# A two-layer graph network on eight cores: paired loads, a split first value product, and a new order of the work

### What is the reference?

```python
def layer0(x, adjacency, Wq, Wk, Wv):
    q = einsum('bnd,ed->bne', x, Wq); k = einsum('bnd,ed->bne', x, Wk); v = einsum('bnd,ed->bne', x, Wv)
    rel = einsum('bnd,bmd->bnm', q, k)
    rel = adjacency.T[None, :, :] * rel
    rel = rel / norm(rel, axis=2, keepdims=True)
    return einsum('bnm,bmd->bnd', rel, v)

def layer1(x, w_qkv, w_proj, b_proj, ln_gamma, ln_beta, attn_mask):   # 8 heads of 32
    q, k, v = split(x @ w_qkv)
    attn = where(attn_mask == 0, -inf, einsum('bhnd,bhmd->bhnm', q, k) * 32 ** -0.5)
    o = einsum('bhnm,bhmd->bhnd', softmax(attn), v)            # back to (b, n, d)
    o = o @ w_proj + b_proj
    return o + (layernorm(o) * ln_gamma + ln_beta)

# x: (64, 128, 256) float32, adj: (128, 128) float32
x = layernorm(x + layer0(x, adj, Wq, Wk, Wv))
x = layernorm(x + layer1(x, w_qkv, w_proj, b_proj, ln_gamma, ln_beta, adj))
```

### What does the change do?

The loads of xT 0 and of wv0T, two each with rows of 1 KB, become two loads xw0 with rows of 2 KB, each with one half of the contraction of both. adj is loaded in the same transfer as xT 1. Six warm-ups run in place of seven, and the two fillers are gone: half of pair 0's values (`first_values(0)`) stands in their place, the other half behind the first projection. ScalarE copies both halves of M, GpSimd rounds M, ScalarE rounds xT 2 and xT 3, VectorE splits xT 1 and copies u. GpSimd rounds wv1 and wproj. The bias is split on GpSimd, from a loaded array of 33 rows, instead of on VectorE. All the engines' lists are in a new order, with other banks. The first two stores change places.

```diff
-    WARM_UP = 7
-    FILL = 2
+    WARM_UP = 6
...
         w0_sb = sb("w0_sb", [128, C, 2 * D])
-        wv0T_sb = sb("wv0T_sb", [128, C, D])
+        xw0_sb = sb("xw0_sb", [128, C, S * N + D])
+        wv0T_sb = xw0_sb[:, :, S * N:S * N + D]
         wqkv_sb = sb("wqkv_sb", [128, C, 3 * D])
         wproj_sb = sb("wproj_sb", [128, C, D])
-        adj_sb = sb("adj_sb", [N, N])
-        bias_rows = sb("bias_rows", [2, D])
-        bias_hi2 = sb("bias_hi2", [2, D], f32r)
+        xT1_adj_sb = sb("xT1_adj_sb", [128, C * S * N + N])
+        adj_sb = xT1_adj_sb[:, C * S * N:C * S * N + N]
+        bias_rows = sb("bias_rows", [33, 2, S * D])
+        bias_hi = sb("bias_hi", [33, S * D], f32r)
         bias_split = sb("bias_split", [128, S, D], f32r)
-        minus_ones = sb("minus_ones", [128, N], f32r)
+        bias_signs = sb("bias_signs", [128, N], f32r)
...
-        xT_sb = sb_pairs("xT_sb", [128, C, S, N])
+        xT_sb = [xw0_sb[:, :, 0:S * N].rearrange("p c (s n) -> p c s n", s=S),
+                 xT1_adj_sb[:, 0:C * S * N].rearrange("p (c s n) -> p c s n", c=C, s=S)]
+        xT_sb += [sb(f"xT_sb{p}", [128, C, S, N]) for p in range(2, PAIRS)]
...
-            def load_xT(p):
-                load(xT_sb[p][:], f"xT{p}", xT_loaded[p])
-
             for c in range(C):
                 load(w0_sb[:, c], f"w0_{c}", wqk0_loaded[c])
             for c in range(C):
-                load(xT_sb[0][:, c], f"xT0_{c}", xT0_loaded[c])
-            for c in range(C):
-                load(wv0T_sb[:, c], f"wv0T_{c}", wv0T_loaded[c])
-            load_xT(1)
-            load(adj_sb[:], "adj", adj_loaded)
-            load_xT(2)
+                load(xw0_sb[:, c], f"xw0_{c}", xw0_loaded[c])
+            load(xT1_adj_sb[:], "xT1_adj", xT_loaded[1])
+            load(xT_sb[2][:], "xT2", xT_loaded[2])
             load_x(0)
             load(wqkv_sb[:], "w_qkv", wqkv_loaded)
-            load_xT(3)
+            load(xT_sb[3][:], "xT3", xT_loaded[3])
...
-                nc.gpsimd.memset(minus_ones[:].bitcast(fp32), -1.0).then_inc(pool_consts, 1)
+                nc.gpsimd.memset(bias_signs[:].bitcast(fp32), 1.0).then_inc(pool_consts, 1)
                 nc.gpsimd.memset(bias_split[:].rearrange("p s d -> p (s d)").bitcast(fp32), 0.0).then_inc(pool_consts, 1)
                 pool.wait_ge(pool_consts, 6)
+                nc.gpsimd.memset(bias_signs[0:1].bitcast(fp32), -1.0).then_inc(pool_consts, 1)
                 nc.gpsimd.affine_select(out=ident[:], in_=ident[:], compare_op=ALU.not_equal, fill=1.0, base=0,
                                         pattern=[[-1, 128]], channel_multiplier=1).then_inc(ident_ready, 1)
+
+            def split_bias_hi():
+                pool.wait_ge(bias_loaded, DMA)
+                rounded(bias_hi[:], bias_rows[:, 0]).then_inc(bias_hi_done, 1)
+
+            def split_bias_lo():
+
+                pool.wait_ge(bias_hi_done, 1)
+                pool.wait_ge(pool_consts, 7)
+                remainder(flat3(bias_split[0:33]), bias_rows[:, 1], bias_hi[:]).then_inc(bias_split_done, 1)
 
             def split_wv0_lo():
                 pool.wait_ge(wv0_hi_done, 1)
                 remainder(wv0_lo[:], wv0T_sb[:], wv0_hi[:]).then_inc(wv0_lo_done, 1)
 
-            def split_xT_hi(p):
-                pool.wait_ge(xT_loaded[p], DMA)
-                rounded(xT_hi[p][:], xT_sb[p][:]).then_inc(xT_hi_done[p], 1)
+            def split_m_hi():
+                for a in range(C):
+                    pool.wait_ge(m_taken[a], 1)
+                rounded(m_hi[:], m_sb[:]).then_inc(m_hi_done, 1)
...
+            def split_wv1_hi():
+                pool.wait_ge(wqkv_loaded, DMA)
+                rounded(wv1_hi[:], wqkv_sb[:, :, 2 * D:3 * D]).then_inc(wv1_hi_done, 1)
+
             def split_wv1_lo():
                 pool.wait_ge(wv1_hi_done, 1)
                 remainder(wv1_lo[:], wqkv_sb[:, :, 2 * D:3 * D], wv1_hi[:]).then_inc(wv1_lo_done, 1)
 
+            def split_wp_hi():
+                pool.wait_ge(wproj_loaded, DMA)
+                rounded(wproj_hi[:], wproj_sb[:]).then_inc(wproj_hi_done, 1)
...
-            constants(); split_xT_lo(1); split_xT_hi(2); split_wv0_lo(); relation_norm(0); x1_deviation(0)
-            split_xT_hi(3); relation_norm(1); split_xT_lo(3); relation_norm(2); x1_deviation(1); x1_deviation(2)
-            split_wv1_lo(); add_beta(0); add_beta(1); split_wp_lo(); relation_norm(3); normalise(0, 3); add_beta(2)
-            normalise(0, 1); x1_deviation(3); normalise(0, 2); normalise(0, 0); normalise(1, 0); normalise(1, 1)
-            normalise(1, 3); normalise(2, 1); normalise(1, 2); normalise(2, 0); normalise(2, 2); normalise(2, 3)
-            o_deviation(0, 0); o_deviation(0, 1); add_beta(3); normalise(3, 2); normalise(3, 1); y1_deviation(0, 0)
-            o_deviation(1, 0); o_deviation(1, 1); normalise(3, 0); normalise(3, 3); y1_deviation(1, 0)
-            y1_deviation(0, 1); o_deviation(2, 0); o_deviation(2, 1); y1_deviation(1, 1); y1_deviation(2, 0)
-            o_deviation(3, 0); y1_deviation(2, 1); o_deviation(3, 1); y1_deviation(3, 0); y1_deviation(3, 1)
+            split_m_hi(); split_xT_lo(2); constants(); split_wv0_lo(); relation_norm(0); split_xT_lo(3)
+            relation_norm(1); x1_deviation(0); split_wv1_hi(); split_bias_hi(); split_wp_hi(); relation_norm(2)
+            x1_deviation(1); x1_deviation(2); add_beta(0); relation_norm(3); add_beta(1); split_wv1_lo()
+            split_bias_lo(); normalise(0, 0); normalise(0, 3); x1_deviation(3); add_beta(2); normalise(0, 1)
+            normalise(1, 3); normalise(0, 2); normalise(1, 0); normalise(1, 2); normalise(1, 1); split_wp_lo()
+            normalise(2, 0); normalise(2, 1); add_beta(3); normalise(2, 3); normalise(2, 2); o_deviation(0, 1)
+            o_deviation(0, 0); normalise(3, 1); normalise(3, 0); y1_deviation(0, 1); o_deviation(1, 0)
+            o_deviation(1, 1); normalise(3, 2); normalise(3, 3); y1_deviation(0, 0); y1_deviation(1, 0)
+            o_deviation(2, 0); o_deviation(2, 1); y1_deviation(1, 1); y1_deviation(2, 0); o_deviation(3, 0)
+            y1_deviation(2, 1); o_deviation(3, 1); y1_deviation(3, 0); y1_deviation(3, 1)
...
-            def split_wv1_hi():
-                scalar.wait_ge(wqkv_loaded, DMA)
-                nc.scalar.copy(wv1_hi[:], wqkv_sb[:, :, 2 * D:3 * D]).then_inc(wv1_hi_done, 1)
-
-            def split_wp_hi():
-                scalar.wait_ge(wproj_loaded, DMA)
-                nc.scalar.copy(wproj_hi[:], wproj_sb[:]).then_inc(wproj_hi_done, 1)
+            def split_xT_hi(p):
+                scalar.wait_ge(xT_loaded[p], DMA)
+                nc.scalar.copy(xT_hi[p][:], xT_sb[p][:]).then_inc(xT_hi_done[p], 1)
...
+            def take_v0_first(s):
+                scalar.wait_ge(v0_first_made, 1)
+                nc.scalar.copy(v0_sb[0][:, s], bank[v0_first_bank[s]][:, 0:D]).then_inc(v0_first_taken[s], 1)
...
-            take_m(1); take_u(0); take_v0(0); take_u(1); sum_squares(0); take_u(2); take_v0(1); split_wqk_hi()
...
+            take_m(0); take_m(1); split_xT_hi(2); take_v0_first(0); split_xT_hi(3); take_v0_first(1); sum_squares(0)
+            split_wqk_hi(); sum_squares(1); take_v0(1); take_v0(2); split_x1T_hi(0); sum_squares(2); take_u(3)
+            take_queries(0); take_keys(0); split_x1T_hi(1); split_x1T_hi(2); sum_squares(3); exps(0, 1); exps(0, 0)
+            take_queries(1); take_keys(1); exps(0, 3); exps(0, 2); exps(1, 3); take_values(0); exps(1, 2)
+            take_queries(2); exps(1, 1); split_x1T_hi(3); exps(1, 0); take_pT(0, 3); take_pT(0, 0); exps(2, 1)
+            take_pT(0, 2); exps(2, 3); exps(2, 0); split_oT_hi(0); take_pT(1, 1); exps(2, 2); take_pT(1, 0)
+            take_pT(1, 2); exps(3, 0); split_oT_hi(1); exps(3, 1); take_pT(2, 0); take_pT(2, 1); take_values(2)
+            take_pT(2, 3); take_pT(2, 2); exps(3, 2); split_oT_hi(2); exps(3, 3); make_x2(0, 1); take_pT(3, 0)
...
-            def take_m(a):
-                dve.wait_ge(m_made[a], 1)
-                nc.vector.tensor_copy(m_sb[:, a], bank[m_bank[a]][:, 0:D]).then_inc(m_taken[a], 1)
...
-            def split_bias():
-
-                dve.wait_ge(bias_loaded, DMA)
-                nc.vector.tensor_copy(bias_hi2[:], bias_rows[:]).then_inc(bias_hi_done, 1)
-                dve.wait_ge(bias_hi_done, 1)
-                dve.wait_ge(ident_ready, 1)
-                for s in range(S):
-                    last = nc.vector.scalar_tensor_tensor(bias_split[0:2, s], bias_hi2[:].bitcast(fp32), ident[0:2, 1:2],
-                                                          bias_rows[:], ALU.mult, ALU.subtract)
-                last.then_inc(bias_split_done, 1)
-
             def split_wv0_hi():
                 for c in range(C):
-                    dve.wait_ge(wv0T_loaded[c], DMA)
+                    dve.wait_ge(xw0_loaded[c], DMA)
                 nc.vector.tensor_copy(wv0_hi[:], wv0T_sb[:]).then_inc(wv0_hi_done, 1)
-
-            def split_m_hi():
-                for a in range(C):
```

(144 more changed lines are left out.)

91 lines of the change are left out of this document (23 added, 68 removed).

### What does the profiler show before the change?

One profiled execution on the slowest core, in us unless ns is written; L12 is line 12 of the kernel. 1 busy time (PEld: TensorE's weight loads), 2 busy tenths in 40 slices (PEclk: granted clock), 3 DMA queues, 4 the chain that ended last, 5 costly groups with the idle time before them and its releaser, 6 DMA issues.

```text
span 80.2 us, 2054 instructions; the slowest of 8 cores (79.7 to 80.2 us)
## 1 busy us (share of the span) xinstructions
PE 70.1 (87%) x690; PEld 62.7 (78%) x690; DVE 63.6 (79%) x264; ACT 51.1 (64%) x193; POOL 47.1 (59%) x68
## 2 busy tenths in 40 slices
PE   4999997999999999999999999999999999666000
PEld 1475897999989999998999999889899898544000
DVE  1002199475969879998999999969999999999970
ACT  6001140505970483999999999999799995585300
POOL 6100085325392709974928458596679896797750
PEclk9999999999999999999999999999999999999995
DMA  1887999950000000000000000000000001014113
GB/s 16 294 151 206 284 330 299 342 204 8 0 0 0 0 0 12 4 0 0 0 0 8 0 0 0 4 12 0 0 0 4 8 0 65 0 53 141 68 65 131
DMA packets 3614, 5.43 MB, mean 68 GB/s; under 512 B 402, under 2 KB 2068, under 8 KB 3604
## 3 DMA queue, kind: packets, MB, share of 16 engines
q1 hardware_dynamic: 3604, 5.31, 21.8%
HBM read 4.26 MB, written 1.05 MB: 66 GB/s over the span
## 4 chain that ended last, share of the span: by engine, by line
PE 51%; DVE 21%; DMA 8%; POOL 7%; issue 6%; SPq 3%; POOLq 1%; DVEq 0%
PE bank L703 29%; DMA xT_sb<-packed 8%; POOL rstd L337 6%; PE bank L858 6%; DVE act L654 5%; PE bank L807 5%; DVE bank L618 4%; DVE stats_sb L573 4%; PE bank L866 3%; PE bank L693 3%; SPq L250 3%; PE bank L817 2%; POOL offset L357 2%; DVE m_lo L473 1%; DVE act L638 1%
## 5 line engine op out<-in xcount | busy, mean ns | idle before, releaser
L436 ACT ACTIVATE prob<-bank,nmax 128x128 f32<-128x128 f32 x64 | 23.2, 430 | 0.1
L369 POOL TENSOR_TENSOR prob<-prob,rinv 128x512 f32<-128x512 f32 x16 | 17.0, 1076 | 6.4 <-DVE rinv L624 6.4
L618 DVE CUSTOM_DVE_ANT_0 bank<-bank,mask_sb 128x128 f32<-128x128 f32 x64 | 16.3, 321 | 1.1 <-PE bank L858 1.0
L436 ACT ACTIVATION_READ_ACCUMULATOR prob<-bank,nmax 128x1 f32 x64 | 16.9, 268 | 0.0
L337 POOL TENSOR_TENSOR rstd<-mean_var,mhalf_c 128x1 f32<-128x1 f32 (+1 forms) x20 | 11.5, 581 | 8.9 <-DVE mean_var L556 5.8
L618 DVE DVE_READ_ACCUMULATOR2_ANT nmax<- 128x1 f32 x64 | 8.9, 139 | 0.0
L866 PE MATMUL bank<-ident,prob 128*128 128x128 f32 x64 | 8.6, 276 | 0.1
L443 ACT COPY prob<-bank 128x512 f32<-128x512 f32 x14 | 7.7, 610 | 0.9 <-PE bank L866 0.9
L866 PEld LDWEIGHTS bank<-ident,prob 128*128 128x128 f32 x64 | 7.0, 141 | 0.8 <-issue 0.3
L295 POOL TENSOR_TENSOR xT_lo<-xT_sb,xT_hi 128x512 fp32r<-128x512 f32 x2 | 2.6, 1322 | 8.0 <-DVE xT_hi L518 8.0
L703 PE MATMUL bank<-x1T_hi,wqk_hi 128*128 128x256 f32 x32 | 6.9, 296 | 0.0
(11 more groups left out here) (108 smaller groups left out, 192.0 us busy)
## 6 DMA issues: line engine op xcount, KB each, us to landing
act<-packed SPq DMA_DIRECT2D x4, 256.0 KB, 8.9
out<-act SPq DMA_DIRECT2D x8, 128.0 KB, 1.9
xT_sb<-packed SPq DMA_DIRECT2D x3, 256.0 KB, 6.6
wqkv_sb<-packed SPq DMA_DIRECT2D x1, 768.0 KB, 8.5
w_sb<-packed SPq DMA_DIRECT2D x2, 256.0 KB, 3.1
xT_sb<-packed SPq DMA_DIRECT2D x2, 128.0 KB, 4.1
wv0T_sb<-packed SPq DMA_DIRECT2D x2, 128.0 KB, 5.4
vectors<-packed SPq DMA_DIRECT2D x1, 256.0 KB, 9.4
```

Source lines behind the costliest of these rows:

```text
L369: nc.gpsimd.tensor_tensor(prob[p][:, r], prob[p][:, r], rinv[p][:, r].unsqueeze(2).to_broadcast([N, J, N]), ALU.mult).then_inc(prob_by_poo ...
L436: last = nc.scalar.activation(prob[p][:, r, j], bank[score_bank[p][r]][:, j * N:(j + 1) * N], ACT.Exp, bias=nmax[p][:, r, j:j + 1], scale= ...
L618: last = nc.vector.tensor_tensor_reduce(out=score, in0=score, in1=mask_sb[:], scale=1.0, scalar=LARGEST, op0=ALU.add, op1=ALU.min, accum_o ...
```

### How long did it take before?

| what | value |
|---|---|
| time, median of 3 runs | 81.58 us |
| the profiled execution's own time | 82.0 us |
| its span, slowest core (core 3) | 80.2 us |
| spans of the eight cores | 79.7 to 80.2 us |
| busy, TensorE / VectorE / ScalarE / GpSimd | 70.1 / 63.6 / 51.1 / 47.1 us |
| share of the chain that ended last: TensorE / VectorE / DMA / GpSimd | 51% / 21% / 8% / 7% |
| busy from 55 to 60 us: TensorE / VectorE / ScalarE / GpSimd | 5.00 / 5.00 / 4.60 / 3.01 us |
| TensorE busy from 65 to 68 us, from 68 to 72 us | 2.88 us of 3, 2.44 us of 4 |
| busy from 72 to 76 us: TensorE / VectorE / ScalarE / GpSimd | 1.53 / 4.00 / 1.81 / 3.03 us |
| VectorE's bias split | 28.48 to 29.66 us |

### Did it help?

The edit cost 4.2% of the run time.

| | before | after |
|---|---|---|
| median of 5 runs | 81.76 us | 85.57 us |
| ratio after / before, 95% interval | | 1.042 [1.037, 1.048] |
| the profiled execution's own time | 82.0 us | 85.68 us |
| spans of the eight cores | 79.7 to 80.2 us | 80.7 to 83.9 us |
| second projection (u 1) starts, median of the cores | 12.50 us | 11.18 us |

In some executions the cores of one die show a lower granted clock and take longer (88.89 and 88.36 us before, 90.11 us after), so every ratio with an interval leaves such executions out; without them the medians are 81.58 and 85.22 us.

The account below looks back on a forecast made before the run. TensorE's chain bounds the kernel, with the start held by loads and M's splitting: 12.79 - 10.3 - 0.87 = 1.6 us at best, less 0.3 for small waits, likeliest 80.3 us, range 79.2 to 81.4.

Parts of the forecast that it names:

- The stretch behind the start has the same matmuls: From 12.79 to about 67 us TensorE has no gap worth naming, so the kernel ends earlier by the start's gain.
- xT 1 about 1.3 us earlier: Loads at the start: 2 KB rows and adj behind xT 1 bring it about 1.3 us earlier; m_lo ends near 10.1.
- Half the values in the wait for M's copies: TensorE's start: M ends near 6.8 us, half the first values fills until 7.7, second projection can start at 10.3.
- 0.3 us for small waits: Taken off the gain for new small waits, as GpSimd gets more splitting in front of its norms.
- The tail is VectorE's: End of the kernel: VectorE bounds the tail, 5.0 us busy in every 5.
- The way to the other side: GpSimd's splits delay x1 or score banks free late; TensorE stands 2 us more than gained: 82.3 us; slower chance 0.05.

### Why was the prediction wrong?

The forecast was 80.3 us, a gain of 1.3; the change cost about 3.6 us, 1.042 [1.037, 1.048] times the kernel before. The main cause is in the new lists of the engines, not in the loads: with the loads, the halved values and the six warm-ups alone on the kernel before, the one execution with all cores at full clock took 81.51 us (81.57 at best for the kernel before), and on one chip the cores at full clock ended at 78.7 to 80.2 us (78.7 to 80.0 before). The largest single piece is a collision of VectorE with GpSimd near 11 us, worth 1.5 us on each core that has it, and the rest mostly a series of smaller waits of TensorE for VectorE.

**"The stretch behind the start has the same matmuls", so what is gained before 12.8 us is gained at the end.** This is the step that failed. The sum treated TensorE's full stretch as work that shifts as a block. It is full only while VectorE and GpSimd deliver in time, and the change put other work in front of what TensorE waits for. VectorE rounds wv0 (0.41 us before, with GpSimd idle beside it) just ahead of its copies of u, and GpSimd starts its splitting of xT 2, and behind it the constants, in the same tenths of a microsecond. Where GpSimd came first the rounding took 2.42 us on most cores, and TensorE stood still 1.24 us, its weight loads 1.4, for u 0. With the constants moved to GpSimd's start the rounding took at most 1.52 us and TensorE's wait on such a core was 0.33. With the rounding on ScalarE the wait was gone: from the second projection to the first scores all eight cores took 18.4 to 18.5 us, as against 19.9 to 20.0 on the cores of the changed kernel that had the full collision, and the kernel took 84.78 us in place of 86.00 on the same chip (1.023 [1.014, 1.032] times the kernel before). In one execution of the changed kernel the cores whose rounding took 0.42 us ended at 80.9 to 81.8 us and those with 2.42 at 82.7 to 83.9. The Trainium skill, page "SBUF — State Buffer", section "Who interferes with whom", says that VectorE and GpSimd take one pair of ports by an exclusive lock, that a copy or cast in a two-port mode needs it, and that the order of issue decides who waits; the trace agrees (0.42 us where VectorE started before GpSimd or within 0.03 us of it, 1.51 or more where GpSimd was 0.1 us ahead). By that rule the wait would last for one GpSimd instruction; one core did it in 1.51 us with the constants behind the splitting, but on the others it was 2.42 us, past the splitting's end into the constants, and here the measurement decides.

**xT 1 about 1.3 us earlier.** Mis-sized: it was first touched at a median of 9.37 us instead of 9.43. The loads did run faster between 5 and 6 us (163 GB/s for 123), but xT 1 now comes with adj, and the 1.3 us had been read off that one microsecond. The engine's list hid it in part: m_lo still ended 1.7 us earlier (11.03 for 12.73), since the mask and M's rounding had been taken out from in front of it. Forecast was 10.1. So the second projection started 1.32 us earlier (median of the cores) and not 2.5, and with 0.87 us of relations behind it the gain at that point is 0.45 us, not 1.6.

**Half the values in the wait for M's copies.** Right in kind and of little use. M was ready earlier than forecast, at 6.2 us for 6.8, but on the slowest core the half values waited 0.96 us for their load and ran from 7.19, so the first projection started at 8.16 us (7.80 before) and the second half ended near 11.0, not 10.3. It cost nothing either, as m_lo came at 11.03.

**0.3 us for small waits.** Far too little even beside the collision. Up to the first scores a core without the collision lost 0.44 us (18.44 us from the second projection, for 18.0 with the relations before). GpSimd's new roundings of wv1 and wproj are behind it: beside them VectorE normalised the first pair's x1 in 1.35 us, and with them back on ScalarE in 0.72, and then a core at full clock took 17.92 us. From the first to the fourth scores the kernel lost another 0.98 us (23.47 for 22.49), mostly at the transposes of x1 of pair 3, for which TensorE's weight loads waited 0.9 us: they now stand ahead of the scores that used to cover VectorE's normalising. With those two put back in the old order, on top of ScalarE's rounding of wv0, the stretch still took 23.4 us and the kernel 84.51, no better: the wait came back as 0.5 us for x1T_lo and 0.3 us for a copy of values. TensorE then waits for VectorE's next products, so its own order did not help here.

**"The tail is VectorE's" and would stay.** Right in the median: from the fourth scores to the end 27.75 us before and 27.9 after. On cores 5 and 6 of the profile it was 29.4, which made them the slowest (83.9 and 83.7 us, the next 82.6): there the granted clock fell to 0.50, the lower of its two levels, from about 72.6 us to 76, and the last attention took 1.75 us instead of 1.08. TensorE had been busy for 1.07 of the 2 us before; on core 4, with much the same, the clock held through its last attention. In the other profile of the changed kernel no core had it and its own time was 85.71 us, so it isn't the main cause. But it adds to the time: on the chip of that profile some core's mean clock was under 0.97 in three of four executions of the changed kernel and in none of seven of the kernel before. Why it comes more often now is not shown.

**The way to the other side** was named (GpSimd's splits delaying VectorE's work) but priced at 82.3 us and given little weight. The price is the forecast plus 2 us; TensorE standing still for 2 us more than the gain of 1.3 would have made 83.6. GpSimd's time had been counted as its own, and not what it takes from VectorE beside it, although the trace before had the same sign: a mask of 128x128 that took 1.29 us beside a splitting of GpSimd (0.22 us in the changed kernel, where GpSimd was idle).

What stays open: with the rounding on ScalarE the kernel is still 1.02 times the kernel before. Since the start alone costs nothing, this is in the lists, the banks and the bias split, which no run separates, and in the lower clock of the tail. No single edit was found that gives it back; putting wv1's and wproj's roundings back on ScalarE took away the wait at 26 us and measured 1.026 [1.019, 1.033], on a chip where the clock was low in parts. With that, ScalarE's rounding of wv0 and the old order of the scores together, a core at full clock was 0.49 us ahead of the kernel before at the first scores, 0.69 late at the fourth and 1.05 at the end (80.9 us for 79.85), so what is left lies behind the first scores. Leaving wv0's rounding on VectorE behind the copies of u was not tried.

### What carries over to other kernels?

A stretch in which the main engine is full says what it costs to shift, not that it will stay full: before counting a gain at its start, look for each operand's producer and what the new order puts ahead of it. Before work is moved between VectorE and GpSimd, lay both lists side by side in time: a rounding of 0.42 us on VectorE took 2.42 where GpSimd's run of operations started first, and it is what stood behind it in VectorE's list that paid. Where eight cores race for this, the slowest decides, so a collision that half the cores escape costs nearly the full amount.

### What did the runs show of the hardware that was not expected?

- A VectorE cast of 128x512 between SBUF tiles took 0.42 us where it started before GpSimd's subtraction, 1.51 or 1.52 where it started during it and GpSimd paused behind it, and 2.42 on eight of nine cores where GpSimd's memsets followed the subtraction without a pause; on the ninth it took 1.51 and the first memset 0.48 us instead of 0.20. A VectorE subtraction of two SBUF tiles was held in the same way: m_lo took 1.79 us instead of 0.69 on one core. So was normalising (two of 128x256): 1.35 us beside GpSimd's roundings, 0.72 without them.
- It is not the same on all cores of one execution: three and five of eight had the 2.42 us in the two profiles of the changed kernel. In the first, VectorE first touched xT 1 between 9.11 and 9.52 us and ScalarE xT 2 between 9.72 and 10.46, depending on the core.
- Six warm-ups instead of seven let M start at 3.76 us instead of 4.14, but TensorE then waited 0.96 us for xw0 (7.19 us), so nothing of it was left.
- On one chip the granted clock was 0.81 for 4.5 to 15 us from about 15 us on in several cores, which made TensorE's stretch from the second projection to the first scores up to 2.1 us longer (20.06 us on a core with it and 17.92 on one without, in one execution).
